# Two expert products moved from ScalarE to GpSimd, a context load moved ahead of the staged expert weights, and a weight cast moved four ticks later

## What was changed

The load of `ctxT1` for batch 0 is issued ahead of the four parts of the expert weights; before, it was issued behind the last of them. The cast of the fourth part moves from tick 2 to tick 6 of step 1. ScalarE makes `XE` for experts 0 and 1 alone, and GpSimd for experts 2 and 3 and then for experts 4 to 7; TensorE waits for both engines before it turns the first four.

```diff
@@ semaphores
-        xe0_ready, xe1_ready, hs_ready, h_ready = sem("xe0_ready"), sem("xe1_ready"), sem("hs_ready"), sem("h_ready")
+        xe0p_ready, xe0_ready, xe1_ready, hs_ready, h_ready = sem("xe0p_ready"), sem("xe0_ready"), sem("xe1_ready"), sem("hs_ready"), sem("h_ready")
@@ constants
-        CASTS = [(0, 6), (0, 14), (0, 22), (1, 2)]
-        EH = NE // 2
+        CASTS = [(0, 6), (0, 14), (0, 22), (1, 6)]
+        EH, EA = NE // 2, 2
@@ SyncE, step
                 if first == 0:
+                    sp.dma_start(ctxT1[:], a["ctxT"][0].rearrange("(c p) n -> p c n", p=P)).then_inc(ctx1_loaded, 16)
 
                     for part in range(MOE_STAGES):
...
                 b = st.batch(0)
-                if b:
-                    if st.batch(1):
-
-                        B.wait_full(sp, st, "v1_2")
-                        settle()
+                if b and st.batch(1):
+                    B.wait_full(sp, st, "v1_2")
+                    settle()
                     sp.dma_start(ctxT1[:], a["ctxT"][b.off].rearrange("(c p) n -> p c n", p=P)).then_inc(ctx1_loaded, 16)
@@ TensorE, ticks 15 and 16
                         pe.wait_ge((xe0_ready, xe1_ready)[half], mid.n(1, 1))
+                        if half == 0:
+                            pe.wait_ge(xe0p_ready, mid.n(1, 1))
@@ ScalarE, tick 13
-                        for e in range(EH):
+                        for e in range(EA):
                             last = nc.scalar.activation(XE[:, e, :], XN[1][:, :], ACT.Copy, scale=gates[:, e:e + 1])
                         last.then_inc(xe0_ready, 1)
@@ GpSimd, tick 13
-                            for e in range(EH, NE):
-                                last = nc.gpsimd.tensor_scalar(XE[:, e, :], XN[1][:, :], gates[:, e:e + 1], 1.0, ALU.mult, ALU.mult)
-                            last.then_inc(xe1_ready, 1)
+                            for half, experts in ((0, range(EA, EH)), (1, range(EH, NE))):
+                                for e in experts:
+                                    last = nc.gpsimd.tensor_scalar(XE[:, e, :], XN[1][:, :], gates[:, e:e + 1], 1.0, ALU.mult, ALU.mult)
+                                last.then_inc((xe0p_ready, xe1_ready)[half], 1)
```

## What the kernel has to compute

```python
scores = jax.nn.sigmoid((xf @ gate_w.T).astype(jnp.float32))
biased = scores + expert_bias
_, sel = jax.lax.top_k(biased, TOP_K)
top_scores = jnp.take_along_axis(scores, sel, axis=-1)
...
routed_in = (xf[token_ids] * scores_sorted[:, None]).astype(x.dtype)
...
h = _masked_grouped_mm(routed_in.astype(jnp.bfloat16), w_up.astype(jnp.bfloat16), onehot)
h = jnp.square(jax.nn.relu(h.astype(jnp.bfloat16)))
routed_out = _masked_grouped_mm(h.astype(jnp.bfloat16), w_down.astype(jnp.bfloat16), onehot)
```

## The kernel as it stood

| | before |
|---|---|
| median of 3 runs | 1124.53 us (1124.24 to 1126.56) |
| the profiled execution's own time | 1125.27 us |
| span of that execution in the profile | 1123.0 us |
| PE (TensorE matmul) busy | 962.1 us, 86% |
| DVE (VectorE) busy | 994.1 us, 89% |
| ACT (ScalarE) busy | 754.7 us, 67% |
| POOL (GpSimd) busy | 734.0 us, 65% |
| chain that ended last, by engine | PE 46%, DVE 24%, ACT 15%, issue 10%, POOL 4%, DMA 1% |
| share of ACT making XE (line 940) in that chain | 2% |

### Its profile

The page is one execution under the profiler, slowest core; times in us unless marked ns, Lnnn a source line. Parts: engine busy times, 40 slices in busy tenths (PEclk is TensorE's granted clock), DMA queues, the critical chain, the costliest instruction groups (busy, mean ns, idle before and its releaser), DMA issues.

```text
span 1123.0 us, 26040 instructions
## 1 busy us (share of the span) xinstructions
PE 962.1 (86%) x8388; PEld 656.8 (58%) x8388; DVE 994.1 (89%) x3205; ACT 754.7 (67%) x1691; POOL 734.0 (65%) x1106
## 2 busy tenths in 40 slices
PE   5668898999898998999898998999898998888773
PEld 3436566666666666666666666666666666556541
DVE  4988998999999999999999999999999999994443
ACT  2555677686867777686867777686867777675631
POOL 3725574776776777676776777676776777666321
PEclk9657899999999999999999999999999999999976
DMA  6240000101010000101010000101010000000000
GB/s 218 79 117 5 27 22 15 35 15 38 16 35 19 26 15 15 39 15 39 15 35 19 27 13 14 38 16 39 15 36 18 26 14 15 22 15 22 9 1 8
DMA packets 25983, 33.84 MB, mean 30 GB/s; under 512 B 3538, under 2 KB 23290, under 8 KB 25850
## 3 DMA queue, kind: packets, MB, share of 16 engines
q1 hardware_dynamic: 25146, 31.91, 9.3%
q10 hardware_dynamic: 704, 0.27, 0.1%
HBM read 22.98 MB, written 1.64 MB: 22 GB/s over the span
## 4 chain that ended last, share of the span: by engine, by line
PE 46%; DVE 24%; ACT 15%; issue 10%; POOL 4%; DMA 1%; ACTq 0%; DVEq 0%; POOLq 0%; another core or an unknown queue 0%; SPq 0%
PE PA L463 14%; DVE V L1202 10%; PE PB L463 9%; DVE R L1223 8%; PE S L463 7%; PE TB L510 6%; PE C L463 3%; PE S0a L463 2%; DVE nb L1132 2%; ACT XE L940 2%; ACT E L978 2%; PE S0b L463 2%; ACT PT L814 2%; ACT E L1003 2%; ACT ER L845 1%
## 5 line engine op out<-in xcount | busy, mean ns | idle before, releaser
L1223 DVE MATCH_REPLACE8 R<-V,R 128x361 f32<-128x361 f32 (+1 forms) x624 | 318.0, 515 | 0.0
L1202 DVE MAX8 V<-R 128x8 f32<-128x361 f32 (+1 forms) x624 | 299.7, 516 | 2.9
L1305 POOL TENSOR_TENSOR WT<-E,ER 128x361 f32<-128x361 f32 (+1 forms) x208 | 198.7, 960 | 99.8 <-ACT ER L845 98.2
L814 ACT ACTIVATE PT<-TB 128x384 f32<-128x384 f32 (+1 forms) x416 | 198.6, 477 | 93.2 <-PE TB L510 91.9
L463 PE MATMUL S<-K,QB 128*128 128x361 f32 (+1 forms) x424 | 163.5, 473 | 3.6 <-POOL QB L1279 3.6
L1132 DVE TENSOR_REDUCE nb<-S 128x1 f32<-128x361 f32 (+1 forms) x196 | 101.0, 515 | 51.1 <-PE S L463 51.0
L510 PE MATMUL TB<-ident_sb,E 128*128 128x128 f32 (+1 forms) x624 | 106.0, 279 | 34.6 <-ACT E L1003 26.4
L510 PE MATMUL TB<-ident_sb,WT 128*128 128x128 f32 (+1 forms) x624 | 107.1, 282 | 23.0 <-POOL WT L1305 20.2
L845 ACT ACTIVATE ER<-R,nb 128x361 f32<-128x361 f32 (+1 forms) x208 | 123.0, 595 | 3.9 <-DVE R L1223 3.9
L1003 ACT ACTIVATE E<-S,nb 128x361 f32<-128x361 f32 (+1 forms) x196 | 109.7, 560 | 20.3 <-DVE nb L1132 19.2
L510 PEld LDWEIGHTS TB<-ident_sb,E 128*128 128x128 f32 (+1 forms) x624 | 68.2, 142 | 76.0 <-issue 31.2
(11 more groups left out here) (173 smaller groups left out, 2159.9 us busy)
## 6 DMA issues: line engine op xcount, KB each, us to landing
ctxT<-in_ctxT SPq DMA_DIRECT2D x32, 361.0 KB, 3.1
KS<-KP SPq DMA_DIRECT2D x32, 180.5 KB, 2.2
PT<-in_w_up SPq DMA_DIRECT2D x4, 704.0 KB, 5.7
PT<-in_w_down SPq DMA_DIRECT2D x8, 256.0 KB, 4.0
Xin<-in_x SPq DMA_DIRECT2D x16, 100.0 KB
QR<-QR SPq DMA_DIRECT2D x32, 50.0 KB, 1.9
out<-X SPq DMA_DIRECT2D x16, 100.0 KB
PT<-in_w_down SPq DMA_DIRECT2D x8, 96.0 KB, 4.1
```

The source lines that it names most:

```text
L814: last = nc.scalar.activation(dst, src, func if bias is None else ACT.Identity, **({} if bias is None else {"bias": bias}))
L1202: ins = nc.vector.max(out=V8[0:n, q, r, :], in_=src)
L1223: ins = nc.vector.match_replace(out=r_of(t)[0:n, :], in_to_replace=V8[0:n, q, r, :], in_values=src, imm_value=GONE)
L1305: nc.gpsimd.tensor_tensor(WT[q][0:n, 0:KEYS], E[ebuf(b, t)][0:n, :], ER[q][0:n, :], ALU.subtract).then_inc(w0_ready, 1)
```

## Forecast, written ahead of the run

No one engine bounds the kernel: VectorE is busy for 89% of the span, TensorE for 86%. The terms sum to 1124.5 - 6.6 - 2.5 = 1115.4 us; predicted 1115.5 us, range 1107 to 1123 us.

## Measured

Run time went down by 1.4%.

The changed kernel takes 1109.66 us (median of 4 runs, 1107.66 to 1111.47). The kernel before took 1125.41 us on the same chip (median of 4 runs, 1124.24 to 1126.56). The ratio is 0.9859, with a 95% interval of 0.9846 to 0.9872: 15.8 us, or 1.4%, faster. The profiled execution of the changed kernel took 1111.47 us, the longest of its four, with a span of 1109.6 us, so the two traces differ by 13.4 us where the medians differ by 15.8 us.

A forecast was written before the change was run, and what follows sets the result against it.

The forecast's parts named there:

- the split: In the middle steps, ScalarE making two XE products instead of four and GpSimd two more: 6.6 us faster over 16 batches.
- the early context load: At the passage into step 1, it removes TensorE's 2.52 us idle time waiting for the context, once: 2.5 us faster.
- a cap of 0.69 us a step: Most a middle step can gain: TensorE's wait behind ScalarE there, 11.0 us over 16 batches.
- 60%: Share taken of the 11.0 us cap, 6.6 us, since VectorE has little idle time and GpSimd's later work moves back 0.96 us.
- GpSimd has the room: GpSimd's two more products, 478 ns each, come in time: last four ready at 113.4, TensorE takes them at 115.2.
- way to a slower kernel: GpSimd's 0.96 us delay reaches negated maxima or weight differences ScalarE and TensorE wait for: adds 5 us, 1129.5 us.
- the fourth cast: On ScalarE in step 1, moved four ticks later; it can hold up other reads by as much, counted as nothing.

## Review

### Why the time came out 15.8 us lower, and what the forecast got wrong

**The main cause.** Two separate things were gained, each about half: one arose once, at the passage from step 0 into step 1, and the other comes from the split of the products, for the most part as 0.49 us in each middle step. With the early context load and the later cast alone, and ScalarE's four products as before, the kernel took 1116.57 us against 1125.91 (ratio 0.9929, interval 0.9903 to 0.9955, 8.0 us); with the two products moved to GpSimd alone it took 1117.57 us (0.9939, 0.9915 to 0.9962, 6.9 us). The sum, 14.9 us, is the whole change within the noise (0.9859, 15.9 us by the ratio). The two traces differ by 13.4 us: 1.5 us before step 1 begins, 6.4 from there to the gates of step 3, 5.3 from there to the gates of step 14, and 0.2 behind them.

**Right: direction, range and both places.** The forecast was 1115.5 us with a range of 1107 to 1123 us; 1109.66 us lies in it. It named the two products on ScalarE and the late context load as what would go. But its sum had 9.1 us of gain, of which 2.5 at the passage, and measured were 15.8 us, of which 8.0 at the passage; the time lies in the range because the range was wide, not because the passage was understood.

**Right in direction and nearly in size: the split.** The forecast took a cap of 0.69 us a step, the time for which TensorE's weight load stood idle behind ScalarE, and 60% of it, 6.6 us over 16 batches. In the trace after, that idle time is gone, ScalarE's products are no longer on the chain, and a step from 3 to 14 takes 62.69 us instead of 63.17: 0.49 us, 70% of the cap. The split alone measured 6.9 us. That the cap was the right one is not shown: TensorE's matmuls at the same place stood idle for 0.30 us only, less than the step gained, so part of the gain arose elsewhere in the step. In one middle step VectorE's waits for TensorE's scores fell from 2.0 to 1.6 us in all. Where the rest was gained was not isolated, and the 60% had no row behind it; that 6.6 us came so near 6.9 is in part luck.

**Right: GpSimd has the room.** The forecast's way to a slower kernel was that GpSimd's 0.96 us of added work would hold up others. With ScalarE's two products left out and nothing added on GpSimd, the middle step took 62.67 us, the same within 0.03 us as with them on GpSimd (62.70). One product took 478 ns on GpSimd and 496 ns on ScalarE. The Trainium skill's page "GPSIMD Engine Reference" says in "Engine selection", where it sets GpSimd against VectorE, that an operation with one input runs on GpSimd at roughly line rate. The products never ran on VectorE; another one-input scaling of 100x256 in f32 did run on both engines in the kernel before, and took 404 ns on GpSimd and 284 ns on VectorE, so there GpSimd was slower by four tenths.

**Too small by the traces: the early context load.** The forecast counted the 2.52 us for which TensorE stood idle, once. Alone the load gave 4.3 us by the ratio (interval 2.0 to 6.4, so the times alone don't refute 2.5 us); from the start of step 1 to its gates in the traces it gave 4.7 us (35.64 to 30.97), and to the gates of step 3, 4.4 us. The forecast left out what followed the idle time. TensorE had been at its half level, a granted clock of 0.50 or 1.2 GHz, since 55 us, so the wait did not bring that level about. The two key projections behind the wait still ran at it and took 2.75 and 2.68 us, where the same took 2.02 and 1.48 us without the wait, with the clock at 0.95 between 70 and 75 us. That made VectorE, which had worked on through the first 2.5 us, wait 3.46 us for its next scores. The wait is not always so dear: in the trace of the kernel with the later cast alone TensorE waited 2.30 us for the context, the clock rose between the two projections (2.75, then 1.48 us), and VectorE waited 1.74 us. The Trainium skill's page "TensorE: Matmul & The Clock Gate", in "What's actually happening", says that the array's clock goes by how busy it has been, 1.2 GHz when idle and 2.4 GHz when busy; the trace shows both levels, but also the half level between 60 and 70 us, where TensorE was busy for 8.5 of 10 us.

**Wrong: the fourth cast.** The forecast called it "moved and not removed" and counted it as nothing. This is the step that failed most, a term put at nothing: with the cast moved alone the kernel took 1119.99 us against 1125.91 (ratio 0.9956, 5.0 us, interval 2.9 to 6.9). At tick 2 of step 1 the cast's 1.91 + 1.05 us stood on ScalarE ahead of a read of the turned weights, behind which came TensorE's matmuls, the turned context, and VectorE's reciprocal: TensorE waited 3.02 us, then ran at the half level (0.50 between 85 and 90 us), and VectorE waited 3.99 and 1.36 us. With the cast moved alone these waits were 0.42 us on TensorE and 0.45 us and nothing on VectorE. At tick 6 the cast costs nothing that can be measured: cut to 4 of its 256 columns there, the kernel took 1111.79 us against 1109.66, and from the start of step 1 to its gates both take 26.94 or 26.95 us. TensorE stands idle for 2.05 us at that place even without the cast, since it waits for GpSimd's layer norm. An instruction is not worth its length wherever it stands: the same 2.9 us cost about 5 us at one tick and nothing four ticks later.

**What the forecast could have read.** The row with 3.02 us of idle time behind ScalarE, and VectorE's waits of 3.46, 3.99 and 1.36 us between 77 and 93 us, were in the trace of the kernel before. Their sum, 8.8 us on VectorE, the busiest engine, is close to the 8.7 us by which the traces of the kernels with load and cast are shorter from the start of step 1 to its gates (35.64 to 26.94 us). Of that, 0.9 us was given back by step 3: counted from the start of step 1 to the gates of step 3, before takes 156.48 us and load and cast together 148.65, which is 7.8 us and agrees with the 8.0 us measured.

**What stays open.** The kernel before and the one with the split alone do the same work up to step 1, and yet it began at 69.89 and 68.17 us; so one trace against another can be off by nearly 2 us. In the kernel before TensorE's granted clock was 0.60 between 45 and 50 us, in the changed one 1.00; but it was 1.00 with the context load alone too, where step 1 began at 69.55 us, so this clock does not tell the early starts from the late ones, and what sets either was not tried. After the gates of step 1 the whole change has a wait of VectorE of 2.59 us with TensorE at the half level, where load and cast alone have 1.23 us, and to the gates of step 3 it takes 150.10 us against 148.65. So from the start of step 1 to there the trace of the whole change gained 1.5 us less than that of load and cast alone; the times are too noisy to show it, and why was not tried.

### What to carry to other kernels

Where a pipeline starts up, price a stall by the waits of the engine that is busiest afterwards, not by the idle time of the engine that stalled: here 2.5 us and 3.0 us on TensorE were 8.8 us on VectorE, of which 7.8 us were still gained two steps on. One-off work on a shared engine belongs beside a wait that exists anyway; look for the tick at which its consumers are already held up by another. A small load whose destination is free should be issued ahead of loads that wait for each other's buffers, since a queue issued in order makes it wait for all of them.

### What the runs showed of the hardware that was not expected

- TensorE's granted clock adds to the cost of short stalls in a sparse stretch. Four projection matmuls of 361 columns took 2.75 us at the half level and 1.38 us at the full one in the same trace, and in the kernel before the clock was 0.53, 0.82, 0.50 and 1.00 in four successive stretches of 5 us.
- Scaling 100x256 from f32 to bf16 takes GpSimd 478 ns and ScalarE 496 ns, so this work could be moved here for its place in the order alone.
- The kernel before varied from 1121.09 to 1130.29 us in 19 runs on one chip, a wider spread than the 5 us that one part of the change is worth; ten runs of such a part gave its ratio to within 0.2%.
